# Expert results summed in PSUM by one-hot products, and gate and up projections as three products of rounded parts

### What is the reference?

```python
def _L0_ffn_ref(x, Wg, W1, W2, W3):      # x is layernormed; D 128, H 352, E 8
    xt = x.reshape(B * S, D)
    scores = xt @ Wg.T
    topk_scores, topk_idx = jax.lax.top_k(scores, 2)
    gate = jax.nn.silu(jnp.einsum('td,ehd->teh', xt, W1))
    up = jnp.einsum('td,ehd->teh', xt, W2)
    y = jnp.einsum('teh,edh->ted', gate * up, W3)
    onehot = jax.nn.one_hot(topk_idx, E, dtype=x.dtype)
    w = jnp.einsum('tke,tk->te', onehot, topk_scores)
    return jnp.einsum('te,ted->td', w, y).reshape(B, S, D)
x = x + attn_a(ln(x)); x = x + ffn(ln(x)); x = x + attn_b(ln(x)); x = x + ffn(ln(x))
```

### Which lines change?

The weights of gate and up are split once, in the first stage: `w_high` is the rounded part (float32r, by ScalarE), `w_in` then holds the rest (by GpSimd). In each slot x is split likewise, and gate and up are each the sum of three float32r products. The result of a slot is scaled with the routing score of its places, split, and multiplied by a one-hot matrix (`spread`, place by token) into two PSUM banks that stay open over all slots; after the last slot the sums are copied out, turned back and added to x. The scores of the places come from a second table product (`p_weight`), token numbers from the first. Rank counting takes two products on running sums; the comparison rows are made in groups of four; fewer products keep TensorE warm. The turns of a slot's hidden values and of a later slot's x share one bank and one copy, now by VectorE.

```diff
# linear attention
+            for n in range(W_CHUNKS):            # GpSimd, 2 chunks
+                at = w_chunk(n)
+                pool.wait_ge(w_high, n + 1)
+                nc.gpsimd.tensor_tensor(c.w_in[:, at].bitcast(F32R), c.w_in[:, at], c.w_high[:, at].bitcast(F32), ALU.subtract).then_inc(zeroed, 1)
+            for n in range(W_CHUNKS):            # ScalarE, between xnt and vk_wo
+                at = w_chunk(n)
+                act.wait_ge(w_here[n], 16)
+                nc.scalar.activation(c.w_high[:, at], c.w_in[:, at], ACT.Copy).then_inc(w_high, 1)
# feed-forward
-    WARM_RANK, WARM_TABLE, WARM_GATHER = 2, 2, 3
+    WARM_RANK, WARM_TABLE, WARM_GATHER = 1, 2, 1
+    XT_LEAD, HID_LAG, DOWN_LAG, SUM_LAG = 2, 1, 2, 3
+    SUM_RING = 3
+    SUM_COLS = HALF * P
+    SUMS = 2
+    STEPS = range(-XT_LEAD, S + SUM_LAG)
# SyncE
-            for j in range(S):
-                sp.wait_ge(y_copied, j + 1)
-                sp.dma_start(y_rows[j * P:(j + 1) * P, :], y_slot[:, j, :]).then_inc(y_stored, 16)
# GpSimd
-            pool.wait_ge(y_stored, 16 * S)
-            for u, (lo, hi) in enumerate(HALVES):
-                for t in range(lo, hi):
-                    for k in range(TOP):
-                        fetch(u, k, t)
# ScalarE
+            for j in STEPS:
+                if 0 <= j < S:
+                    act.wait_ge(both_ready, j + 1)
                     nc.scalar.activation(hid[j % HID_RING][:, 0:HID], p_gate[j % 2][:, 0:HID], ACT.Silu).then_inc(silu_done, 1)
+                x = j + XT_LEAD
+                if x < S:
+                    act.wait_ge(turn_copied, turned_at(j))
+                    nc.scalar.activation(x_parts[x % 3][:, 0, :], turned[j % 3][:, HID_PAD:], ACT.Copy).then_inc(x_high, 1)
+                done = j - DOWN_LAG
+                if 0 <= done < S:
+                    ...
+                    act.wait_ge(y_ready, done + 1)
+                    nc.scalar.activation(y_parts[done % SUM_RING][:, 0, :], p_y, ACT.Copy,
+                                         scale=weight_at[:, done:done + 1]).then_inc(high_done, 1)
+            act.wait_ge(summed, S)
+            nc.scalar.activation(y_sum[0][:], sum_half(0), ACT.Copy).then_inc(sum_copied[0], 1)
# VectorE
-            for n in range(ITEMS):
-                nc.vector.tensor_scalar(at_row[:, n, :], c.pack_r["minus_iota"], low[:, n:n + 1], None, ALU.is_equal).then_inc(item_ready, 1)
+            for n in range(0, ITEMS, GROUP):
+                nc.vector.tensor_tensor(at_row[:, n:n + GROUP, :], ..., ALU.is_equal).then_inc(item_ready, 1)
+            for j in STEPS:
+                nxt = j - 1
+                if 0 <= nxt < S:
+                    ...
+                    nc.vector.tensor_scalar(spread[nxt % SUM_RING][:], token_codes[:], token_at[:, nxt:nxt + 1], None,
+                                            ALU.is_equal).then_inc(spread_done, 1)
+                hidden, x = turns(j)
+                if hidden or x:
+                    dve.wait_ge(turn_ready, turned_at(j))
+                    at = slice(0 if hidden else HID_PAD, HID_PAD + P if x else HID_PAD)
+                    nc.vector.tensor_copy(turned[j % 3][:, at], p_turn[:, at]).then_inc(turn_copied, 1)
+                if 0 <= j < S:
                     dve.wait_ge(silu_done, j + 1)
                     nc.vector.tensor_tensor(h, h, p_up[j % 2][:, 0:HID], ALU.mult).then_inc(mult_done, 1)
+                if x:
+                    nxt = j + XT_LEAD
+                    dve.wait_ge(x_high, nxt + 1)
+                    nc.vector.tensor_tensor(parts[:, 1, :], turned[j % 3][:, HID_PAD:], parts[:, 0, :].bitcast(F32), ALU.subtract).then_inc(x_low, 1)
+                done = j - DOWN_LAG
+                if 0 <= done < S:
+                    dve.wait_ge(high_done, done + 1)
+                    nc.vector.scalar_tensor_tensor(out=parts[:, 1, :], in0=p_y, scalar=weight_at[:, done:done + 1],
+                                                   in1=parts[:, 0, :].bitcast(F32), op0=ALU.mult, op1=ALU.subtract).then_inc(low_done, 1)
+            dve.wait_ge(summed, S)
+            nc.vector.tensor_copy(y_sum[1][:], sum_half(1)).then_inc(sum_copied[1], 1)
             for u, (lo, hi) in enumerate(HALVES):
+                dve.wait_ge(back_ready, u + 1)
+                nc.vector.tensor_tensor(c.x[:, lo:hi, :], c.x[:, lo:hi, :], p_back[u][:, 0:HALF * P].rearrange("p (t d) -> p t d", d=D),
+                                        ALU.add).then_inc(x_added, 1)
# TensorE
-            for back in range(1, T + 1):
-                nc.tensor.matmul(p_rank[:, back * E:(T + 1) * E], ones[:], chosen[:, 0:T + 1 - back, :].rearrange("p t e -> p (t e)"), ...)
+            nc.tensor.matmul(p_rank[:, 0:E * PITCH], ones[:], running[:].rearrange("p e t -> p (e t)"), ...)
+            for j in STEPS:
+                if 0 <= j < S:
+                    experts[j] = pe.value_load(expert[0:1, j:j + 1], min_val=0, max_val=E - 1)
+                    pe.wait_ge(x_low, j + 1)
+                    if j >= 2:
+                        pe.wait_ge(mult_done, j - 1)
+                    for m, (x_part, w_part) in enumerate(((0, 0), (0, 1), (1, 0))):
+                        for n, bank_of in enumerate((p_gate, p_up)):
+                            last = nc.tensor.matmul(bank_of[j % 2][:, 0:HID], x_parts[j % 3][:, x_part, :],
+                                                    w_parts[w_part][:, bass.ds(experts[j], 1), n, :].rearrange("p a h -> p (a h)"),
+                                                    start=m == 0, stop=m == 2)
+                    last.then_inc(both_ready, 1)
+                hidden, x = turns(j)
+                if (hidden or x) and j > STEPS[0]:
+                    pe.wait_ge(turn_copied, turned_at(j - 1))
+                if hidden:
+                    pe.wait_ge(mult_done, j - HID_LAG + 1)
+                    ...                          # three turns of hid, as before
+                if x:
+                    ...                          # waits for the gather, one turn of x
+                done = j - DOWN_LAG
+                if 0 <= done < S:
+                    pe.wait_ge(turn_copied, turned_at(done + HID_LAG))
+                    if done >= 1:
+                        pe.wait_ge(low_done, done)
+                    ...                          # down projection, as before
+                added = j - SUM_LAG
+                if added >= 0:
+                    pe.wait_ge(spread_done, added + 1)
+                    pe.wait_ge(low_done, added + 1)
+                    for n in range(2):
+                        for m in range(SUMS):
+                            last = nc.tensor.matmul(p_sum[m], y_parts[added % SUM_RING][:, n, :],
+                                                    spread[added % SUM_RING][:, m * SUM_COLS:(m + 1) * SUM_COLS],
+                                                    start=added == 0 and n == 0, stop=added == S - 1 and n == 1)
+                    last.then_inc(summed, 1)
```

More of the change, by code:

```diff
@@ L250, in attention_a @@
     HALVES = ((0, CT), (CT, TILES))
+    W_CHUNKS = 2
     with ExitStack() as ctx:
@@ L292, in attention_a, with w_chunk @@
         zeroed = s.sem("zeroed")
+        w_here = [s.sem(f"w_here{n}") for n in range(W_CHUNKS)]
+        w_high = s.sem("w_high")
+        def w_chunk(n):
+            return slice(n * E // W_CHUNKS, (n + 1) * E // W_CHUNKS)
         block = ctx.enter_context(nc.Block())
@@ L305, in _ @@
             sp.dma_start(c.pack_r.all[:], io["pack_r"]).then_inc(later_in, 16)
-            for e in range(0, E, E // 4):
-                at = slice(e, e + E // 4)
-                sp.dma_start(c.w_in[:, at], io["w_in"][:, at]).then_inc(later_in, 16)
+            for n in range(W_CHUNKS):
+                sp.dma_start(c.w_in[:, w_chunk(n)], io["w_in"][:, w_chunk(n)]).then_inc(w_here[n], 16)
             for e in range(0, E, E // 2):
@@ L462, in feed_forward @@
         at_row = s.sb("at_row", [P, ITEMS, P], F32R)
-        place_index = s.sb("place_index", [P, TOP, T], I32)
+        weight_parts = s.sb("weight_parts", [P, 2, ITEMS], F32R)
+        slot_weight = s.sb("slot_weight", [P, ITEMS, 2, CODES], F32R)
+        token_at = s.sb("token_at", [P, CODES])
+        weight_at = s.sb("weight_at", [P, CODES])
+        token_codes = s.sb("token_codes", [P, T * P])
+        spread = [s.sb(f"spread{u}", [P, T * P], F32R) for u in range(SUM_RING)]
+        x_parts = [s.sb(f"x_parts{u}", [P, 2, P], F32R) for u in range(3)]
+        y_parts = [s.sb(f"y_parts{u}", [P, 2, D], F32R) for u in range(SUM_RING)]
+        y_sum = [s.sb(f"y_sum{u}", [P, HALF * P]) for u in range(2)]
         x_index = s.sb("x_index", [P, CODES], I32)
@@ L468, in feed_forward @@
         x_slot = s.sb("x_slot", [P, S, D])
-        xt = [s.sb(f"xt{u}", [P, P]) for u in range(2)]
         hid = padded.hid
-        hid_t = [s.sb(f"hid_t{u}", [P, HID_PAD]) for u in range(2)]
-        y_slot = s.sb("y_slot", [P, S, D])
```

(85 more changed lines are left out.)

113 lines of the change are left out of this document (47 added, 66 removed).

### What does the profiler show before the change?

One profiled execution on the slowest core, in us unless ns is written; L12 is line 12 of the kernel. 1 busy time (PEld: TensorE's weight loads), 2 busy tenths in 40 slices (PEclk: granted clock), 3 DMA queues, 4 the chain that ended last, 5 costly groups with the idle time before them and its releaser, 6 DMA issues. The chain is left out here.

```text
span 345.5 us, 5266 instructions; the slowest of 8 cores (338.1 to 345.5 us)
## 1 busy us (share of the span) xinstructions
PE 279.4 (81%) x1714; PEld 191.0 (55%) x1714; DVE 184.8 (53%) x491; ACT 143.9 (42%) x317; POOL 84.7 (25%) x95
## 2 busy tenths in 40 slices
PE   7489998999997000887999999999999797999900
PEld 3366753887886000444667676776666454777700
DVE  6737371443442044387988778888832351434402
ACT  1103202444443001478557767766778211344300
POOL 9300016344320673108001102000000005442053
PEclk9788669999999655599899999999999959999955
DMA  7970101222261111002000200200000001267112
GB/s 187 328 257 7 57 0 53 47 54 63 53 49 30 46 53 30 2 0 62 3 0 2 61 2 0 64 2 1 2 2 1 30 2 30 46 56 53 34 46 61
DMA packets 10650, 16.19 MB, mean 47 GB/s; under 512 B 2080, under 2 KB 7584, under 8 KB 10624
## 3 DMA queue, kind: packets, MB, share of 16 engines
q1 hardware_dynamic: 8640, 11.79, 11.7%
q0 software_dynamic: 1984, 4.07, 8.4%
HBM read 10.74 MB, written 3.54 MB: 41 GB/s over the span
## 5 line engine op out<-in xcount | busy, mean ns | idle before, releaser
L1055 DVE TENSOR_REDUCE s_row_max<-s_bank 128x1 f32<-128x512 f32 x128 | 80.7, 683 | 15.0 <-PE s_bank L1184 14.9
L994 ACT ACTIVATE s_prob<-s_bank 128x512 f32<-128x512 f32 x128 | 69.0, 607 | 31.3 <-PE s_bank L1212 30.6
L530 POOL DMA_INDIRECT f_x_slot<-x_rows,f_x_index x38 | 36.1, 949 | 92.2 <-DVE f_x_index L640 52.2
L1212 PE MATMUL s_bank<-s_q_st,k_pad 128*128 128x256 f32 x256 | 56.1, 309 | 0.8 <-ACT s_whole L981 0.6
L727 PE MATMUL f_bank<-w_in,f_xt 128*128 x152 | 53.3, 473 | 2.9 <-ACT f_xt L567 2.0
L1184 PE MATMUL s_bank<-k_pad,s_q_st 128*128 128x512 f32 x128 | 52.7, 426 | 1.9 <-DVE s_row_max L1055 1.5
L1212 PEld LDWEIGHTS s_bank<-s_q_st,k_pad 128*128 128x128 f32 x256 | 44.0, 193 | 18.3 <-ACT s_prob L994 9.3
L652 DVE TENSOR_TENSOR hid<-hid,f_bank 128x352 f32<-128x352 f32 x38 | 19.8, 521 | 59.6 <-PE f_bank L727 51.7
L1225 PE MATMUL s_bank<-s_prob,v_all 128*32 128x256 f32 x512 | 34.3, 385 | 0.4 <-ACT s_prob L994 0.4
L743 PE MATMUL f_bank<-w_out,f_hid_t 128*128 x228 | 32.1, 277 | 1.6 <-ACT f_y_slot L581 1.6
L727 PEld LDWEIGHTS f_bank<-w_in,f_xt 128*128 128x128 f32 x152 | 25.8, 189 | 12.8 <-issue 4.8
(11 more groups left out here) (134 smaller groups left out, 306.6 us busy)
## 6 DMA issues: line engine op xcount, KB each, us to landing
w_in<-in_w_in SPq DMA_DIRECT2D x4, 704.0 KB, 11.1
y_rows<-f_y_slot SPq DMA_DIRECT2D x38, 64.0 KB
w_out<-in_w_out SPq DMA_DIRECT2D x2, 768.0 KB, 15.9
k_pad<-s_k_st SPq DMA_DIRECT2D x12, 128.0 KB, 2.4
pack_b<-in_pack_b SPq DMA_DIRECT2D x1, 777.0 KB, 18.2
f_x_slot<-x_rows,f_x_index POOLq DMA_INDIRECT x38, 2.8
x<-in_x SPq DMA_DIRECT2D x2, 256.0 KB, 4.2
x_rows<-xn SPq DMA_DIRECT2D x2, 256.0 KB, 3.4
```

Of the source, the lines that this page charges most:

```text
L530: nc.gpsimd.indirect_dma_start(x_slot[:, j, :], None, x_rows, bass.IndirectOffsetOnAxis(ap=x_index[:, j:j + 1].bitcast(U32), axis=0)).then ...
L994: nc.scalar.activation(prob[n % (2 * GH)][:].rearrange("p a q -> p (a q)"), e_bank(n)[:], ACT.Exp, scale=SCALE).then_inc(exp_done, 1)
L1055: nc.vector.reduce_max(row_max[u % 2][:, t, h, half:half + 1], p_s[n % RING][:], AX_X).then_inc(max_done, 1)
L1212: last = nc.tensor.matmul(e_bank(n)[:, a * UQ:(a + 1) * UQ], k_pad[g % 2][h][:, first:first + P], q_st[g][:, at:at + UQ], start=True, stop ...
```

### How fast was the old version?

| engine | busy us | share of the span |
|---|---|---|
| TensorE products | 279.4 | 81% |
| TensorE weight loads | 191.0 | 55% |
| VectorE | 184.8 | 53% |
| ScalarE | 143.9 | 42% |
| GpSimd | 84.7 | 25% |

### What was expected?

The prediction took TensorE to bound the slots, with a wait through memory behind them. It summed 348.1 - 19 - 10 (ways back) + 20.5 (slots) - 3 (routing) - 1.5 (attention) + 1 (first slot) to about 336 us, range 328 to 344.

### What happened to the run time?

The edit saved 2.8% of the run time.

The changed kernel took 339.07 us (median, 338.74 to 339.88); the kernel before, beside it on the same chip, 348.58. The ratio is 0.9723, with a 95% interval of 0.9691 to 0.9754: faster by 2.8%, about 9.5 us. The prediction said 336 us, in 328 to 344.

What follows compares the result with a forecast made beforehand.

Steps and rivals of the forecast that it cites:

- That TensorE bounds the slots: Feed-forward slots: TensorE sets their length, about 3.0 us in the first and 2.5 in the second; periods 3.05 and 2.6.
- The six products of gate and up: In each slot: six rounded products of 352 columns take 0.95 us in place of 1.23.
- That VectorE gets there too: In each slot: VectorE needs about 3.0 us in the first feed-forward and 2.4 in the second.
- its three items: VectorE's work in a first feed-forward slot: 1024-wide comparison 1.1 us, 512-wide copy 0.65, product and two rests 1.1.
- The ways back: Behind the last slot: store, fetches and adds go, saving 19 us in the first feed-forward and 10 in the second.
- the longer drain: Behind the last slot: with PSUM copy, transposes and adds, 6 us left in the first feed-forward, 4 in the second.
- the slots, put at 16.6 and 4.1 us more: Both feed-forwards: dearer slots cost 0.72 us x 23 plus 0.27 x 15, about 20.5 us.
- The split's 0.28 us a slot: Gate and up in each slot: three rounded products each take 0.95 us together in place of 1.23.
- the first stage, which the sum left at no cost: First stage, where the weights are split: the sum to 336 us has no term for it.
- The routing: Before the slots: two rank products for nine and fewer warming products save 3 us; first slot's longer way costs 1.
- Softmax attention: Stage after the first feed-forward: a TensorE not idle for 28 us before it saves 1.5 us.
- The feared case: In the slots: in-order waits between three engines line up, slots take 3.7 and 3.2 us, kernel 357; slower given 0.09.

### Why was the prediction right, and where its sum was off?

The change is faster because a fixed wait at the end of each feed-forward was exchanged for a smaller cost in each slot. Before, every result went to memory, and when the last was stored GpSimd fetched 16 and then 8 tiles back, one every 1.25 us, with nothing else to do; from the last result copied out of PSUM to the next stage this took 27.7 us in the first feed-forward and 16.5 to the end of the kernel in the second. Now it takes 6.6 and 4.0: 33.7 us less. In return the slots, whose length TensorE sets, took 72.6 us in place of 56.8 and 45.7 in place of 38.4: 23.1 us more. With the sums in PSUM alone, gate and up in float32 as before, the kernel took 342.84 us against 348.75, so most of the gain is theirs; the split of gate and up brings it to 339.07.

- **That TensorE bounds the slots** was right. A slot had been put at 3.05 us in the first feed-forward and 2.6 in the second and took 2.99 and 2.54. Leaving out two of its four sum products, with all the work of the other engines kept, brought it in the first feed-forward from 2.99 to 2.54 us. In the second it brought 2.54 to only 2.48, so there another limit is close. The six products of gate and up, put at 0.95 us (the row quoted for them gives 0.99), took 0.96.
- **That VectorE gets there too**, at 3.0 us a slot in the first feed-forward (its three items add up to 2.85), was wrong. The 1024-wide comparison had been put at 1.1 us from a copy out of PSUM, at about 1 ns an element; it took 0.76, and the 512-wide one 0.48, so an element costs 0.55 ns. A comparison from SBUF with a scalar runs at nearly twice the rate of a read from PSUM (0.69 us for 512 columns). The Trainium skill, in "VectorE: DVE Perf Modes", section "Mode 2×_2P — use both read ports for one tensor", says that an operation with one tensor in SBUF can take two float32 elements a cycle; the trace agrees. VectorE sat idle 0.6 us in a slot, and this error did not move the forecast, since TensorE's bound was as high.
- **The ways back**, 19 and 10 us saved with the longer drain, were right in kind and measured 21.1 and 12.6; the slots, put at 16.6 and 4.1 us more, took 15.8 and 7.3 more. Together they changed by -5.4 us in the first feed-forward, where the terms gave -2.4, and by -5.2 in the second, where they gave -6. In the second that is two misses that nearly cancel. The steady period there was right, but not every slot is steady: the granted clock over these slots was 0.94, where it had been 1.00.
- **The split's 0.28 us a slot** came to 0.23: 3.22 us a slot without it, 2.99 with it.
- **The step that failed is the first stage, which the sum left at no cost.** It grew by 2.9 us. GpSimd makes the rests of the weights there in two instructions of 6.1 us, and a VectorE add that reads both operands from SBUF, on the path that ends the stage, took 5.8 us in place of 0.69: it ended when GpSimd did. With an eighth of that subtraction the adds took 0.69 each again, the stage was 5.2 us shorter and the kernel's ratio to before fell from 0.9723 to 0.9564, 5.5 us. So the stall alone costs some 5 us. That the stage grew by only 2.9 was luck: a 128x4 VectorE instruction early in it no longer stood behind GpSimd's clearing of tiles (6.7 us before, 1.0 after), and the adds began 1.8 us earlier. The Trainium skill, in the "GPSIMD Engine Reference", section "8. Key points", says that GpSimd shares its interfaces to SBUF with VectorE and contends with VectorE instructions that have two SBUF inputs or run in a 2-port perf mode. This case's trace agrees on the first: adds with one operand in PSUM, running beside the same subtraction, kept their 0.42 us.
- **The routing**, put at 3 us saved and 1 lost, gave nothing: +1.3 and -0.5 us on the slowest core; over all cores the first took 20.6 to 21.3 us before and 21.5 to 23.2 after. In the first feed-forward the rank products did shrink and the first gather went out 16.1 us after the stage began, against 17.0. But the second table product, for the scores, took 3.6 us at the lower level of the clock (granted 0.50 from 51.7 to 57.3 us), and with the warming product behind it kept TensorE busy until 57 us; only then was the first x turned, and its way to the first gate product (copy, rounded part, rest) was 1.9 us against 0.95. Over this whole routing the granted clock was 0.58 against 0.68 before, and 0.56 in the two variants of the changed kernel without the stall. Whether the warming products that were taken out cost that clock, no run tested.
- **Softmax attention**, put at 1.5 us saved because TensorE isn't idle for 28 us before it, took 1.3 us less on the slowest core, which looks right and is luck. This can't be credited to the idle time: in the kernel before, after the same idle time, five of the eight cores took 132.9 to 133.1 us, and after the change all eight took 133.0 to 133.8. The slowest core before had a granted clock of 0.96 in this stage, after 0.98.

So the forecast of 336 us came 3 us too low, about what the first stage grew; the losses of the routing were made good by slots and ways back, which came out 2 us better than put. The feared case, that the waits between engines line up and the slots take 3.7 and 3.2 us, didn't come.

The parts don't add up. The kernel before with the split alone took 362.11 us, 3.7% more than before, although beside the sums the split pays. Its first stage and routing explain 6.6 us of it. In its slots TensorE waited 9.2 us for gathered rows on the slowest core, and its granted clock there was 0.97 and 0.92 in place of 1.00. Gathering ten slots ahead in place of six left the kernel's time as it was (364.39 us), but not because it does nothing: four of the eight cores came down by 8 us and the other four, which set the time, did not. What holds those is open.

### What carries over to other kernels?

A wait that stands once behind a loop can be worth more than work inside it, even on the engine that bounds the loop: count it in slots (27.7 us was 12 slots) before refusing the dearer loop body. Work given to GpSimd isn't free because GpSimd is idle: ask which VectorE instructions with two SBUF operands run beside it, and put it where those are off the path or have an operand in PSUM. Cutting it into pieces frees VectorE but lengthens GpSimd's own time. And before you credit a change with 1 or 2 us of a stage, look at that stage on every core, before and after: softmax attention seemed to gain 1.3 us here, and its spread over the cores of one run was 2.3.

### What did the runs show of the hardware that was not expected?

- A VectorE instruction with two SBUF operands didn't share with a GpSimd instruction of 6.1 us but stood behind it to its end (5.8 us for 512 columns); beside GpSimd instructions of 0.93 us it took 0.9 to 1.4.
- A short VectorE instruction with one SBUF operand (128x4, 0.17 us alone) can stand behind a whole row of GpSimd instructions and not only one: in the kernel before it started at 4.89 us and ended at 11.61, past four clearings of 0.95 us and two of 1.81.
- 2816 columns of GpSimd's subtraction took 6.1 us in one instruction; 5632 columns took 12.2 us in two and 15.1 in sixteen, two of which were slowed by VectorE's adds (1.38 us for 0.93).
- Float32r products of 352 columns went at 0.16 us each, six in 0.96; a float32 gate and up took 1.18 in the kernel with the sums alone (88.42 to 89.60), so three rounded products cost four fifths of one float32 product.
